# A row picked by TensorE in every 24th instead of every 32nd step of a segmented scan

## The edit

TensorE picks the rows of steps 23 and 47 of a round of three windows (48 steps) instead of step 31 of a round of two windows (32 steps). Stages one and two have eight such rounds each, and the last has seven. The 13 comparisons of a pick fall on steps 1 to 20 of its 24 steps (before: every second step from 3 to 27 of 32). The ring of rows in PSUM has four slots in two banks throughout; the third stage runs in the same rounds, with no pick in them, and its other work keeps its order.

```diff
--- before.py
+++ after.py
@@ -55,12 +55,26 @@
 
 PAIRS = NT // 2
 PASS = PAIRS + 1
-TWOS = (WIN - 3 * PASS) // 2
-TWO0 = WIN - 2 * TWOS
-
-B_TWOS = PAIRS // 2
-D_SLOT = 2 * (B_TWOS + 1)
-assert PAIRS == 2 * B_TWOS
+RWIN = 3
+TWICE, ONCE = (RWIN * U // 2 - 1, RWIN * U - 1), (RWIN * U - 1,)
+D_PICKS = ()
+OC = 4
+OCH = -(-NT // OC)
+B_ROUNDS = PAIRS // RWIN
+D_ROUNDS = (PAIRS - 1) // RWIN
+E_ROUNDS = (WIN - 3 * PASS) // RWIN
+E0 = WIN - RWIN * E_ROUNDS
+C_PICK = len(TWICE) * B_ROUNDS
+D_PICK = 2 * C_PICK
+E_PICK = D_PICK + len(D_PICKS) * D_ROUNDS
+assert PAIRS == RWIN * B_ROUNDS
+
+
+def pick_times(picks):
+    span = RWIN * U // max(len(picks), 1)
+    return [[q * span + 1 + c * (span - 5) // (OCH - 1) for c in range(OCH)] for q in range(len(picks))]
+
+
 UNITS = 2 * PASS
 
 
...
-        pairs_early, pairs_late = pair_slots((0, 6)), pair_slots((0, 6, 3, 7))
-        early_banks, late_banks = (4, 5), (1, 2)
+        pairs = pair_slots((0, 6))
+        early_banks, d_banks, late_banks = (4, 5), (3, 7), (1, 2)
...
-            def window(w, steps=U):
-                for u in range(steps):
+            def window(w, picked=()):
...
                         pool.wait_ge(row_weighted, w * U + u + 4)
                         pool.sem_inc(waits_carried, 1)
+                    if u in picked:
+                        continue
                     pool.indirect_dma_start(out=ring[:, u, 0:RW], out_offset=None, in_=tbl[:, :],
...
-            def twos(n, w0):
+            def singles(n, w0):
+                with pool.Fori(w0, w0 + n) as w:
+                    window(w)
+
+            def rounds(n, w0, picks):
                 with pool.Fori(0, n) as i:
-                    window(i * 2 + w0)
-                    window(i * 2 + (w0 + 1), U - 1)
+                    for h in range(RWIN):
+                        window(i * RWIN + (w0 + h), [p - h * U for p in picks])
 
             for ps in range(2):
-                twos(B_TWOS, ps * PASS)
+                rounds(B_ROUNDS, ps * PASS, TWICE)
                 window(ps * PASS + PAIRS)
-            with pool.Fori(2 * PASS, TWO0) as w:
-                window(w)
-            twos(TWOS, TWO0)
+            window(2 * PASS)
+            rounds(D_ROUNDS, 2 * PASS + 1, D_PICKS)
+            singles(E0 - (2 * PASS + 1 + RWIN * D_ROUNDS), 2 * PASS + 1 + RWIN * D_ROUNDS)
+            rounds(E_ROUNDS, E0, TWICE)
 
             pool.wait_ge(indices_copied, 2 * WIN + 2)
             for h in range(2):
...
-            def window(w, hook, pair, last_slot, chosen_i=None, banks=None):
+            def window(w, hook, slot, picked=None, banks=None):
...
-                        act.wait_ge(max_stepped, w * U + (U + u + 2 - pr))
-                        act.wait_ge(sums_stepped, w * U + (U + u + 2 - pr))
+                        act.wait_ge(max_stepped, w * U + (U + u + 2 - len(pairs)))
+                        act.wait_ge(sums_stepped, w * U + (U + u + 2 - len(pairs)))
                         act.sem_inc(waits_carried, 1)
                     row, weight = ring[:, u, 0:BF], ring[:, u, BF:BF + 1]
-                    if u == U - 1 and chosen_i is not None:
+                    if picked and u in picked:
+                        k = picked[u]
                         row, weight = bank[banks[1]][:, 0:BF], row_weight
-                        act.wait_ge(chosen_used, chosen_i * OCH + (OCH + 2))
+                        act.wait_ge(chosen_used, k * OCH + (OCH + 2))
                         act.activation(weight, bank[banks[1]][:, BF:BF + 1], ACT.Copy).then_inc(row_weight_made, 1)
-                        act.wait_ge(row_weight_made, chosen_i * 2 + 2)
-                    elif u == U - 1:
-                        act.wait_ge(row_gathered[u], last_slot * 16 + 16)
+                        act.wait_ge(row_weight_made, k * 2 + 2)
                     else:
-                        act.wait_ge(row_gathered[u], w * 16 + 16)
-                    act.activation(pair[u % pr][:, 0:BF], row, ACT.Copy)
...
-            def twos(n, w0, k0, slot0, hook, pair, banks):
-
+            gathered = [0] * U
...
+            def rounds(n, w0, k0, picks, banks, hook=None):
+                base = list(gathered)
+                per = [RWIN - sum(p % U == u for p in picks) for u in range(U)]
+                starts = [q * (RWIN * U // len(picks)) for q in range(len(picks))]
+                with act.Fori(0, n) as i:
+                    for h in range(RWIN):
+                        def at(u):
+                            for q in range(len(picks)):
+                                if starts[q] == h * U + u:
+                                    spread_index(i * (RWIN * U) + (w0 * U + picks[q]), i * len(picks) + (k0 + q))
+                            if hook:
+                                hook(i * RWIN + h, u)
+                        window(i * RWIN + (w0 + h), at, lambda u: i * per[u] + (base[u] + h - sum(p % U == u and p // U < h for p in picks)),
+                               {p - h * U: i * len(picks) + (k0 + q) for q, p in enumerate(picks) if p // U == h}, banks)
+                for u in range(U):
...
-            act.wait_ge(max_stepped, 2 * PASS * U + U)
             act.wait_ge(out_map_biased, 1)
-            with act.Fori(0, PAIRS) as i:
-                window(i + 2 * PASS, lambda u: pass_d(i, u), pairs_late, i + D_SLOT)
-            window(2 * PASS + PAIRS, lambda u: pass_d(PAIRS, u, 1), pairs_late, PAIRS + D_SLOT)
-            with act.Fori(3 * PASS, TWO0) as w:
-                window(w, None, pairs_late, w + (D_SLOT - 2 * PASS))
-
-            twos(TWOS, TWO0, 2 * B_TWOS, TWO0 - PASS * 2 + D_SLOT, None, pairs_late, late_banks)
...
+            d0 = 1 + RWIN * D_ROUNDS
+            singles(PAIRS - d0, 2 * PASS + d0, lambda i, u: pass_d(i + d0, u))
+            single(2 * PASS + PAIRS, lambda u: pass_d(PAIRS, u, 1))
+            singles(E0 - 3 * PASS, 3 * PASS)
+            rounds(E_ROUNDS, E0, E_PICK, TWICE, late_banks)
 
...
-            def choose(w, k, banks, hook=None):
-
-                pe.wait_ge(diagonal_made, k + 2)
-                pe.matmul(bank[banks[0]][:, 0:P], ones[:, :], index_diag, start=True, stop=True).then_inc(index_row_made, 1)
-                pe.wait_ge(row_weighted, w * U + U)
-                for c in range(OCH):
-                    if hook:
-                        hook(c)
-                    pe.wait_ge(chosen_made, k * OCH + (c + 1))
-                    for n in range(c * OC, min((c + 1) * OC, NT)):
-                        mm = pe.matmul(bank[banks[1]][:, 0:RW], chosen[:, c % 2, n - c * OC, :], TB3[:, n, :], start=(n == 0), stop=(n == NT - 1))
-                    mm.then_inc(chosen_used, 1)
-                if hook:
-                    hook(OCH)
+            def rounds(i, w, k0, picks, banks, others=()):
+
+                left = list(others)
+
+                def others_until(t):
+                    while left and left[0][0] <= t:
+                        left.pop(0)[1]()
+
+                for q, times in enumerate(pick_times(picks)):
+                    k = i * len(picks) + (k0 + q)
+                    others_until(q * (RWIN * U // len(picks)))
+                    pe.wait_ge(diagonal_made, k + 2)
+                    pe.matmul(bank[banks[0]][:, 0:P], ones[:, :], index_diag, start=True, stop=True).then_inc(index_row_made, 1)
+                    pe.wait_ge(row_weighted, w * U + (q * (RWIN * U // len(picks)) + U))
+                    for c in range(OCH):
+                        others_until(times[c])
+                        pe.wait_ge(chosen_made, k * OCH + (c + 1))
+                        for n in range(c * OC, min((c + 1) * OC, NT)):
+                            mm = pe.matmul(bank[banks[1]][:, 0:RW], chosen[:, c % 2, n - c * OC, :], TB3[:, n, :], start=(n == 0), stop=(n == NT - 1))
+                        mm.then_inc(chosen_used, 1)
+                others_until(RWIN * U)
 
             pe.wait_ge(bases_copied, done(NT - 1))
             pe.wait_ge(gain_in_weights, 2)
...
             comb_unit(1, 0, 1)
-            with pe.Fori(0, B_TWOS - 1) as i:
-                choose(i * 2, i, early_banks, lambda c: [comb_unit(i * 4 + (2 + j), i * 2 + (2 + j) // 2, j % 2) for j in range(4) if UNIT_AT[j] == c])
-            k = B_TWOS - 1
-            choose(k * 2, k, early_banks, lambda c: [comb_unit(k * 4 + 2 + j, k * 2 + (2 + j) // 2, j % 2, 2 if j == 2 else 1)
-                                                     for j in range(3) if UNIT_AT[j] == c])
+
+            def comb_round(i, units=2 * RWIN):
+                rounds(i, i * RWIN, 0, TWICE, early_banks, [
+                    (4 + HW * j, lambda j=j: comb_unit(i * (2 * RWIN) + (2 + j), i * RWIN + (2 + j) // 2, j % 2, 1 if units > j + 1 or units == 2 * RWIN else 2))
+                    for j in range(units)])
+
+            with pe.Fori(0, B_ROUNDS - 1) as i:
+                comb_round(i)
...
+
+            with pe.Fori(0, B_ROUNDS - 1) as i:
+                keys_rounds(i)
```

(233 more changed lines are left out.)

1 line of the change is left out of this document (removed).

## The computation

```python
msg = bases[src]                                  # (206250, 128): edges and one loop per node
agg_sym = segment_sum(msg * sym_w[:, None], dst)
agg_sum = segment_sum(msg, dst)
agg_max = segment_max(msg, dst)
aggregated = stack([agg_sym, agg_sum, agg_max], axis=1)
h = einsum('nhk,nkf->nhf', weightings, aggregated)
...
q = softmax(q, axis=-2) * SCALE                   # attention over all nodes, 4 heads of 32
k = softmax(k, axis=-1)
context = einsum('bhdn,bhen->bhde', k, v)
out = rmsnorm(einsum('bhde,bhdn->bhen', context, q) @ w_out + b_out, g_out)
...
x = x + ffn(layernorm(x))                         # 8 experts of three 256x256 layers
```

## The kernel as it stood

| what | value |
|---|---|
| median of 3 runs | 3168.46 us |
| profiled execution, its own time | 3171.83 us |
| span of the profile | 3170.1 us |
| TensorE busy (L1040: the matmuls of the picks) | 2050.8 us (661.1 us, 3430 of 357 ns) |
| VectorE busy (L1508: the comparisons) | 2362.3 us (297.2 us, 455 of 653 ns) |
| ScalarE busy | 1558.3 us |
| GpSimd busy | 1666.6 us |
| wait of L736 for gathered rows | 643.2 us |

### Profiler output for the unedited kernel

The page is one execution under the profiler, slowest core; times in us unless marked ns, Lnnn a source line. Parts: engine busy times, 40 slices in busy tenths (PEclk is TensorE's granted clock), DMA queues, the critical chain, the costliest instruction groups (busy, mean ns, idle before and its releaser), DMA issues.

```text
span 3170.1 us, 51133 instructions
## 1 busy us (share of the span) xinstructions
PE 2050.8 (65%) x11199; PEld 1767.2 (56%) x11199; DVE 2362.3 (75%) x5760; ACT 1558.3 (49%) x5069; POOL 1666.6 (53%) x1751
## 2 busy tenths in 40 slices
PE   5455666566666422222135555488799999999998
PEld 4354555455555311111134455377688888888898
DVE  6677777777777677777767777599667776777776
ACT  3344444455555566666644444355644333333343
POOL 6577777777777777777777777676310000000000
PEclk9677777777787655555566766699899999999999
DMA  7566666666666666666666666533100000000000
GB/s 211 170 233 234 231 229 227 227 236 234 229 228 227 225 226 227 226 222 226 221 214 213 213 218 222 193 60 53 60 6 8 8 8 8 8 8 8 14 8 10
DMA packets 176780, 477.58 MB, mean 151 GB/s; under 512 B 41496, under 2 KB 99576, under 8 KB 151832
## 3 DMA queue, kind: packets, MB, share of 16 engines
q1 hardware_dynamic: 113576, 358.07, 30.0%
q0 software_dynamic: 59600, 117.17, 15.7%
q10 hardware_dynamic: 3488, 0.86, 0.1%
HBM read 151.34 MB, written 324.64 MB: 150 GB/s over the span
## 4 chain that ended last, share of the span: by engine, by line
PE 32%; DMA 21%; POOL 16%; issue 14%; DVE 8%; ACT 7%; DVEq 1%; ACTq 0%; POOLq 0%; SPq 0%
DMA R<-scratch_table,iw 19%; PE bank L1209 17%; POOL R L610 15%; PE bank L1225 9%; ACT bank L737 3%; PE bank L1160 3%; DVE AUX L1670 2%; DVE R L1525 2%; ACT bank L736 2%; POOL R L591 2%; DVE R L1522 1%; PE bank L1123 1%; ACT L736 1%; PE bank L1234 1%; DMA scratch_table<-TB 0%
## 5 line engine op out<-in xcount | busy, mean ns | idle before, releaser
L610 POOL DMA_INDIRECT R<-scratch_table,iw x1533 | 1449.0, 945 | 467.2 <-issue 412.3
L1040 PE MATMUL bank<-TB,AUX 128*128 128x132 f32 x3430 | 661.1, 357 | 361.8 <-DVE AUX L1508 358.5
L1522 DVE SCALAR_TENSOR_TENSOR R<-R,AUX,bank 128x128 f32<-128x128 f32 x1568 | 537.0, 342 | 459.8 <-ACT bank L737 443.6
L1040 PEld LDWEIGHTS bank<-TB,AUX 128*128 128x128 f32 x3430 | 588.2, 254 | 448.2 <-DVE AUX L1508 435.3
L736 ACT ACTIVATE bank<-R 128x128 f32<-128x128 f32 x1533 | 414.7, 271 | 757.8 <-DMA R<-scratch_table,iw 643.2
L1525 DVE SCALAR_TENSOR_TENSOR R<-R,AUX,bank 128x256 f32<-128x256 f32 x1568 | 744.5, 475 | 0.3 <-issue 0.2
L737 ACT ACTIVATE bank<-R 128x128 f32<-128x128 f32 x1533 | 540.3, 352 | 0.0
L881 ACT ACTIVATE TB<-bank,bnb,bns 128x512 f32<-128x512 f32 (+1 forms) x416 | 290.0, 750 | 421.0 <-PE bank L1209 420.5
L1027 PE MATMUL bank<-AUX 128*128 128x224 f32 (+2 forms) x588 | 191.2, 479 | 291.0 <-DVE AUX L1605 220.6
L1816 DVE CAST TB_rounded<-TB 128x1024 fp32r<-128x1024 f32 (+1 forms) x208 | 138.5, 666 | 242.3 <-PE bank L1209 153.6
L1027 PEld LDWEIGHTS bank<-AUX 128*128 128x128 f32 x588 | 138.1, 286 | 322.6 <-issue 257.3
(11 more groups left out here) (314 smaller groups left out, 2468.4 us busy)
## 6 DMA issues: line engine op xcount, KB each, us to landing
scratch_sums<-R SPq DMA_DIRECT2D x194, 1024.0 KB
scratch_maxes<-R SPq DMA_DIRECT2D x194, 512.0 KB
R<-scratch_table,iw POOLq DMA_INDIRECT x1533
AUX<-scratch_xt SPq DMA_DIRECT2D x147, 128.0 KB
scratch_xt<-AUX SPq DMA_DIRECT2D x49, 128.0 KB
X<-in_x SPq DMA_DIRECT2D x3, 2048.0 KB, 19.4
out_y<-X SPq DMA_DIRECT2D x10, 512.0 KB
AUX<-in_L_ffn_W SPq DMA_DIRECT2D x16, 256.0 KB, 4.6
```

What stands on the lines that cost most here:

```text
L610: pool.indirect_dma_start(out=ring[:, u, 0:RW], out_offset=None, in_=tbl[:, :], in_offset=bass.IndirectOffsetOnAxis(ap=iw[:, u:u + 1], axi ...
L1040: mm = pe.matmul(bank[banks[1]][:, 0:RW], chosen[:, c % 2, n - c * OC, :], TB3[:, n, :], start=(n == 0), stop=(n == NT - 1))
L1522: v.scalar_tensor_tensor(out=stm[:, u, :], in0=stm[:, pv, :], scalar=neg[:, bass.ds(w * U + u, 1)], in1=pair[u % len(pair)][:, 0:BF], op0= ...
```

## Measured

Change in run time: +0.16%.

The changed kernel takes 3174.7 us (median of 20 runs, 3170.68 to 3179.61) against 3169.85 us of the kernel before (20 runs, 3167.95 to 3173.49): a ratio of 1.0016, with an interval from 1.0009 to 1.0022. It is slower by 5 us, where the 11 gathers less were to save 13.8 us. Its profiled execution took 3172.97 us, with a span of 3171.2.

What follows compares the result with a forecast made beforehand. GpSimd's gathers were taken to bound the scan. From 3168.5 us, 13.8 us for 11 gathers fewer were subtracted and 1.5 us for small stalls added, giving 3156 us, between 3151 and 3176.

Steps and rivals of the forecast that it cites:

- The pace: Scan over 1568 steps: GpSimd sets it, with one indirect gather per step not picked by TensorE, 1.250 us each.
- The saving: GpSimd's gathers in the scan: picks rise from 35 to 46, removing 11 gathers, 13.8 us on the path setting the end.
- the load of VectorE: First stage: a new period of 24 steps has 25.0 us of work in 28.75 us, which leaves 3.7.
- the wait at the picked row: VectorE, each period: last comparison three steps ahead instead of four; estimated 2 us, within the 3.7 left.
- The way to the other side: Denser comparison, matmul and ScalarE copy close a period only in 29.75 us; 46 us longer, near 3201; slower given 0.15.
- The matmuls of a pick: TensorE, per pick: 49 x 0.357 = 17.5 us, claimed to fit in the period too.
- The ring of four slots in the third stage: PSUM rows fall from eight to four, nothing picked; 16 gathered rows in SBUF should absorb jitter; no separate cost given.

## Afterwards

### Why the prediction was wrong

The main cause: VectorE's loop of the first stage grew from 231 to 359 instructions, and where it lies in the program parts of it have to be fetched anew in every pass. VectorE stands still twice for about 3 us in each of the seven passes behind a branch, at its first instruction and at its 18th, 40.5 us in the stage, and the stage took 503.7 us instead of the 485 that its gathers ask for. With the loop moved by 30 idle instructions and nothing else changed, the waits left the first stage, it took 486.0 us, and the kernel 3155.9 us instead of 3174.7.

- The pace was right: one gather in 1.250 us sets the scan, in every stage in which VectorE keeps up.
- The saving was right: 11 gathers less are 13.8 us. With the loops moved the changed kernel took 3155.9 to 3157.7 us, 10.8 to 12.6 us under the 3168.5 of the kernel before on the same chip; the forecast of 3156 us is that of the kernel without the waits.
- The step that failed is the load of VectorE, "25.0 us of work in 28.75 us, which leaves 3.7 for the wait at the picked row". The work was sized well: the eight rounds took 480.4 us, 30.0 for a period of 24 steps, and by the stretch from 300 to 500 us (163.78 of 200 busy) that holds 24.6 us. The waits for ScalarE and TensorE are (27.1 + 6.9) / 16 = 2.1 us a period, as estimated. What the sum had not are the fetches, 41.9 / 16 = 2.6 us with all that is put down to issue. Together that is 29.3 of the 30.0 us measured, above 28.75, and VectorE became the bound of this stage alone. I had counted an engine's busy time and its waits for others as all there is, and the length of its code as free.
- The way to the other side was named by its size (a period of 29.75 us, measured 30.0 in the first stage) but not by its cause, the denser chain of comparison, matmul and copy. With the same picks and the loop moved the first stage took 486 us instead of 503.7, and so the chain isn't it. Nor did it touch the last stage, which picks as densely: 440.2 us against 443.7 before.
- The matmuls of a pick do fit, but "49 x 0.357 = 17.5 us" is not their time. The trace has 3430 / 35 = 98 of them a pick, and they overlap, so that TensorE was busy with them for 661.1 / 35 = 18.9 us a pick before, and for 743.4 / 46 = 16.2 in the changed kernel. That the product came near is luck.
- The ring of four slots in the third stage, which was to cost nothing, cost GpSimd next to nothing: its 400 gathers from window 51 to window 76 took 501.4 us before and 501.7 in the changed kernel. VectorE's stretch lasted 498.8 us instead of 495.9, with the fetches and without them (498.5), because its steps lay 11.5 us behind their gathers at the start of the stage before and 9.5 now, and 5.9 and 6.5 at its end. A kernel with the ring alone changed wasn't run.

How the fetches work is partly settled. The Trainium skill (Runtime: NRT & Kernel Launch, "Instruction fetch mechanics") says that the sequencer keeps 512 instructions for most engines, reads ahead only in a straight line, and has to wait for a transfer when a taken branch leads out of the part that it holds. The trace agrees in kind: 2.8 to 3.4 us at the first instruction behind the branch in the loops of 344 and 359 instructions where the kernel first had them, and none with loops of 231 instructions or fewer. The page has two blocks of 256 instructions. That does not fit. If a block begins at the first stage's 18th instruction, where its second wait stands, then by blocks of 256 the loops of the second stage (347 instructions) and of the third (344) would both cover two, and only the third waited. In the changed kernel the packets of the instruction queue that grew are 1.06 MB / 129 = 8 KB, while those of the other instruction queue are 1.11 MB / 68 = 16 KB. The measurement decides. Four blocks of 128, which together are the page's 512 and of which the fourth is given up to reading ahead, fit the places of the waits in all six kernels that were run; they are inferred from these places, and not seen.

### What to carry to other kernels

When a change makes a loop body longer, count the instructions of each engine's body, and look for idle time put down to "issue" right behind the branch and for packets on the instruction queues in the stretch of the loop. The price depends on where the loop lies, so that a few idle instructions ahead of it, placed in a wait that is there anyway, can be worth more than the change itself (here 19 us for 30 of them). A wait of 3 us a round cost nothing in the third stage, where VectorE had that much room in the round. In the first stage 40.5 us of waits made the stage 17.7 us longer (503.7 against 486.0 without them): only what goes beyond the room costs. Add such waits to the engine's load before asking whether the load fits.

### What was not expected of the hardware

- A loop of 359 instructions on VectorE ran with no fetch at all when moved by 24 or 30 instructions, and with two waits of about 3 us in each pass behind a branch where it lay first; a loop of 347 instructions ran without a wait there, and with one when moved by 30.
- The second wait came only where it lay close behind the branch: 17 instructions behind the first wait in the first stage, and 21 in the third stage when that was moved by 30. Before that move the same place lay about 50 instructions behind the start of the third stage's loop, and only the first wait was there. It would be the start of the next block; that is inferred.
- TensorE's granted clock rose with its load: 0.78 of full speed from 300 to 500 us before and 0.83 in the changed kernel, means of its two levels (1.2 and 2.4 GHz), and the mean of its matmuls for the picks fell from 357 to 323 ns, so that the picks cost TensorE 743.4 us against 661.1, or 1.12 times as much for 46 / 35 = 1.31 times the picks.
